# Category lookups with a stationary table in four column strips, attention products in row strips, and late ids folded into the bias

### What does this kernel compute?

```
def _attention_pool(seq, tgt, w1, b1, w2, b2):
    t = jnp.broadcast_to(tgt[:, None, :], seq.shape)
    cat = jnp.concatenate([seq, t, seq - t, seq * t], axis=-1)
    h = jax.nn.relu(cat @ w1 + b1)            # 96 hidden numbers an item
    logits = h @ w2 + b2
    w = jax.nn.softmax(logits, axis=1)
    return jnp.sum(w * seq, axis=1)
...
cand = jnp.concatenate([emb_item_id[cand_item_id], emb_item_cat[cand_item_cat]], axis=-1)
exp_seq = jnp.concatenate([emb_item_id[exp_item_id], emb_item_cat[exp_item_cat]], axis=-1)
ipv_seq = jnp.concatenate([emb_item_id[ipv_item_id], emb_item_cat[ipv_item_cat]], axis=-1)
exp_out = _attention_pool(exp_seq, cand, att_w1, att_b1, att_w2, att_b2)
ipv_out = _attention_pool(ipv_seq, cand, att_w1, att_b1, att_w2, att_b2)
x = jnp.concatenate([num_feat1[:, None], num_feat2[:, None], user, cand, exp_out, ipv_out], axis=1)
h = jax.nn.relu(_bn_eval(x @ fc1_w + fc1_b, ...))     # 200
h = jax.nn.relu(_bn_eval(h @ fc2_w + fc2_b, ...))     # 80
y = sigmoid(h @ fc3_w + fc3_b - log(1 / score - 1))
```

### Which lines change?

- The lookups turn round: the table parts (128 rows x 32 columns, bf16) are stationary and the one-hot columns stream, in four strips of 32 output partitions, one for each 32 lanes. All 50 positions are looked up this way, in four blocks of 12, 12, 13 and 13 positions, and the three parts are added up in PSUM. The output is already transposed; ScalarE copies it for the products, and VectorE transposes it in 32x32 blocks back into the item rows for the pooling.
- Two one-hot buffers hold a block each, and every one of the 32 chunks of a group (4 blocks x 8 table chunks) has its own count on a semaphore.
- The hidden products are split into a category part (32 rows of the array, four strips with four candidates) and an id part (64 rows, two halves). The id part covers the first 24 positions as the difference to the last item; the last item's share is in the bias. Positions from 24 on get id products only if some lane of the group needs them.
- Id rows are transposed in pairs, 12 transposes of 128x128 a group in place of 50 of 128x96.
- The gathers of categories are dropped; id rows from 24 on are gathered all 26 or not at all.
- The four hidden sets, the logits, the weights and the one-hot chunks are interleaved anew on TensorE, ScalarE and VectorE.

The core of the diff (removed lines are left out, since the kernel before is shown above; the order of the calls in a round stands behind the functions, TensorE first, VectorE last; constants: HEAD 24, HALF 12, REST 13, STRIPS 4, COLS 4, LANES 32, CC 8, NCH 32, AHEAD 16):

```diff
+BLOCKS = [(0, HALF), (HALF, HALF), (HEAD, REST), (HEAD + REST, REST)]
...
+                def lookups(lo, hi):
+
+                    if last_one:
+                        return
+                    for n in range(lo, hi):
+                        m, c = n // CC, n % CC
+                        a, w = BLOCKS[m]
+                        if c == 0 and not (first and m < 2):
+                            pe.wait_ge(cat_moved, NBLK * g + m - 1)
+                            pe.nop(nofuse=True)
+                        pe.wait_ge(onehot_ready, NCH * g + n + 1)
+                        pe.nop(nofuse=True)
+                        for k in range(PARTS):
+                            for r in range(STRIPS):
+                                s = slice(r * LANES, (r + 1) * LANES)
+                                last = nc.tensor.matmul(
+                                    cp[m % 2][s, 0:w * LANES], cat_parts[:, c, k, :],
+                                    onehot[m % 2][:, c, 0:w * P].rearrange("p (l x) -> p l x", x=P)[:, :, s],
+                                    start=(c == 0 and k == 0), stop=(c == CC - 1 and k == PARTS - 1))
+                        last.then_inc(chunk_used, 1)
+
+                def hidden(i):
+
+                    if first:
+                        return
+                    pe.wait_ge(w_ready, COLS * b + i + 1)
+                    pe.nop(nofuse=True)
+                    if i == 0:
+                        pe.wait_ge(cat_kept, NBLK * (b + 1))
+                        pe.nop(nofuse=True)
+                        pe.wait_ge(tp_taken, (NF + NR) * (b + 1))
+                        pe.nop(nofuse=True)
+                    else:
+                        pe.wait_ge(hid_ready, GB * b + COLS * i)
+                        pe.nop(nofuse=True)
+                    def columns(r, lo, end):
+                        return hb[r][0:D, 0:ROW].rearrange("d (q l) -> d q l", l=LQ)[:, :, lo:end]
+
+                    def begin_cats(lo, end, stop):
+                        for r in range(STRIPS):
+                            s = slice(r * D_CAT, (r + 1) * D_CAT)
+                            nc.tensor.matmul(columns(r, lo, end), w_cat[s, i, :], catT[v][s, i::COLS, lo:end],
+                                             start=True, stop=stop)
+
+                    def add_ids(r, h, turned_ids, lo, n, stop):
+                        s = slice(h * D_ID, (h + 1) * D_ID)
+                        return nc.tensor.matmul(columns(r, lo + h * n, lo + (h + 1) * n), w_id[s, COLS * r + i, :],
+                                                turned_ids[s, r * LANES + i:(r + 1) * LANES:COLS, :], start=False, stop=stop)
+
+
+                    begin_cats(HEAD, LQ, True)
+                    with pe.If_cmp(reach[v], 1, "IS_EQ"):
+                        begin_cats(HEAD, LQ, False)
+                        for x in range(2):
+                            pe.drain()
+                            for r in range(STRIPS):
+                                add_ids(r, (r + x) % 2, restT, HEAD, REST, x == 1)
+                        pe.drain()
+                    begin_cats(0, HEAD, False)
+
+                    for r in (0, 2):
+                        add_ids(r, 0, idT, 0, HALF, False)
+                        add_ids(r + 1, 1, idT, 0, HALF, False).then_inc(half_added, 1)
+                    for r in (0, 2):
+                        pe.wait_ge(half_added, 2 * COLS * b + 2 * i + r // 2 + 1)
+                        pe.nop(nofuse=True)
+                        add_ids(r + 1, 0, idT, 0, HALF, True)
+                        add_ids(r, 1, idT, 0, HALF, True).then_inc(hid_put, 1)
...
+                    for i in range(PAIRS):
+                        for h in range(2):
+                            l = i + h * HALF if i < HALF else HALF + i + h * REST
+                            c = 2 * (i % 2) + h
+                            last = nc.tensor.matmul(pool_sums[c * m:(c + 1) * m, :], lane_sel[:, l, :],
+                                                    rows[v][:, i, h * D:(h + 1) * D], start=(i < 2), stop=(i >= PAIRS - 2))
+                        if i % PC == PC - 1:
                             last.then_inc(chunk_pooled, 1)
...
+                def turn_pairs(f, i0, n):
+                    for i in range(n):
+                        last = nc.tensor.transpose(fill_of(f)[:, i, :], rows[u][:, i0 + i, D_CAT:D_CAT + 2 * D_ID], ident[:, :])
+                    return last
...
+                    seen = 0
+                    for f, (i0, n) in enumerate(HEAD_FILLS):
+                        while SPARED[seen][0] < HALF + i0 + n:
+                            with pe.If(needed > SPARED[seen][0]):
+                                wait_for_gathered(seen)
+                            with pe.Else(), pe.If_cmp(overwritten[u][seen], 1, "IS_EQ"):
+                                wait_for_filled(seen)
+                            seen += 1
+                        turn_pairs(f, i0, n).then_inc(tp_put, 1)
+                    assert seen == len(SPARED) - 1
+                    with pe.If(needed > HEAD):
+                        pe.reg_mov(reach[u], 1)
+                        wait_for_gathered(seen)
+                        for f, (i0, n) in enumerate(REST_FILLS):
+                            if NF + f >= STRIPS:
+                                pe.wait_ge(tp_taken, (NF + NR) * g + NF + f - STRIPS + 1)
                                 pe.nop(nofuse=True)
...
+                lookups(0, 1)
+                if not first and not second:
+                    gather_pooled(g - 2)
+                lookups(1, 5)
+                hidden(0)
+                lookups(5, 7)
+                if not last_one and not final:
+                    turn_indices(g + 1)
+                lookups(7, 9)
+                hidden(1)
+                add_logits(0)
+                lookups(9, 13)
+                hidden(2)
+                add_logits(1)
+                lookups(13, 17)
+                hidden(3)
+                add_logits(2)
+                lookups(17, 20)
+                add_logits(3)
+                lookups(20, 28)
+                spread_weights()
+                lookups(28, NCH)
+                pool_rows()
+                turn_items()
...
+                def keep_hidden(i):
+
+                    if first:
+                        return
+                    for r in range(STRIPS):
+                        if r % 2 == 0:
+                            act.wait_ge(hid_put, 2 * COLS * b + 2 * i + r // 2 + 1)
+                        if r == 0 and not (second and i < 2):
+                            act.wait_ge(logit_add, COLS * b + i - 1)
+                        act.nop(nofuse=True)
+                        act.activation(hid[:, (STRIPS * i + r) % HB, :], hb[r][0:D, 0:ROW], ACT.Relu,
+                                       bias=tgtT[:, bass.ds(b * GB + COLS * r + i, 1)]).then_inc(hid_ready, 1)
...
+                def keep_items(put, fills, count, f0, dst):
+
+                    for f, (i0, n) in enumerate(fills):
+                        act.wait_ge(put, count * g + f + 1)
+                        act.activation(dst[:, :, i0:i0 + n].rearrange("p x i -> p i x"), fill_of(f0 + f)[:, 0:n, :],
+                                       ACT.Identity, bias=neg_last[:, :]).then_inc(tp_taken, 1)
...
+                def make_onehot(lo, hi):
+
+                    for n in range(lo, hi):
+                        m, c = n // CC, n % CC
+                        a, w = BLOCKS[m]
+                        if n == 0:
+                            dve.wait_ge(cat_spread[u], 16 * (t + 1))
+                        if n % 4 == 0 and not (first and n < AHEAD):
+                            dve.wait_ge(chunk_used, NCH * g + n + 4 - AHEAD)
+                        V.tensor_scalar(onehot[m % 2][:, c, 0:w * P], cat_of[u][:, a * P:(a + w) * P],
+                                        table_row[:, c:c + 1], None, ALU.is_equal).then_inc(onehot_ready, 1)
+
+                def move_cats(n, u, m):
+
+                    a, w = BLOCKS[m]
+                    dve.wait_ge(cat_kept, NBLK * n + m + 1)
+                    if m == 0 and not (isinstance(n, int) and n < 2):
+                        dve.wait_ge(chunk_pooled, NC * (n - 1))
+                    V.transpose(cats_of(u, a, w), cp[m % 2][:, 0:w * LANES]).then_inc(cat_moved, 1)
+
+                def make_weights(i):
+
+                    if not first:
+                        dve.wait_ge(hid_put, 2 * COLS * b + 2 * (i + 1))
+                    V.scalar_tensor_tensor(out=w_cat[:, i, :], in0=prod_cat[:, :],
+                                           scalar=cand_cats[:, bass.ds(g * COLS + i, 1)], in1=wseq_cat[:, :],
+                                           op0=ALU.mult, op1=ALU.add)
+                    for r in range(STRIPS):
+                        last = V.scalar_tensor_tensor(out=w_id[:, COLS * r + i, :], in0=prod_id[:, :],
```

(79 more changed lines are left out.)

600 lines of the change are left out of this document (288 added, 312 removed).

### Where does the old version spend its time?

The page is one execution under the profiler, slowest core; times in us unless marked ns, Lnnn a source line. Parts: engine busy times, 40 slices in busy tenths (PEclk is TensorE's granted clock), DMA queues, the critical chain, the costliest instruction groups (busy, mean ns, idle before and its releaser), DMA issues.

```text
span 5681.9 us, 206913 instructions
## 1 busy us (share of the span) xinstructions
PE 5295.9 (93%) x75160; PEld 3874.7 (68%) x75160; DVE 4519.6 (80%) x14249; ACT 2552.0 (45%) x5022; POOL 3776.0 (66%) x3363
## 2 busy tenths in 40 slices
PE   5999999999999999999999999999999999999998
PEld 4677667667766766776677677667767766776765
DVE  6888878888887888888788888878888887888872
ACT  2444444444444444444444444444444444444443
POOL 7666766666666666666666666776767767667763
PEclk9999999999999999999999999999999999999999
DMA  3333333323333333332333333333333324333431
GB/s 54 51 52 60 52 51 60 51 50 59 53 51 51 60 52 52 51 61 51 51 60 51 51 56 57 51 51 60 51 51 53 60 51 53 61 51 52 52 59 11
DMA packets 173855, 300.32 MB, mean 53 GB/s; under 512 B 103559, under 2 KB 116681, under 8 KB 156745
## 3 DMA queue, kind: packets, MB, share of 16 engines
q0 software_dynamic: 105728, 95.37, 22.3%
q1 hardware_dynamic: 67403, 193.27, 10.2%
HBM read 286.95 MB, written 1.45 MB: 51 GB/s over the span
## 4 chain that ended last, share of the span: by engine, by line
PE 86%; ACT 8%; issue 5%; POOL 1%; DVE 0%; ACTq 0%; DMA 0%; SPq 0%; POOLq 0%; DVEq 0%
PE cp L503 34%; PE hp L487 12%; PE tp L597 12%; PE cp L487 9%; PE lp L457 8%; PE lp L536 5%; PE misc L522 4%; ACT hid L678 4%; ACT seq_area L720 4%; PE hp L630 1%; POOL rows L333 1%; PE misc L545 0%; PE misc L426 0%; PE misc L425 0%; ACTq L678 0%
## 5 line engine op out<-in xcount | busy, mean ns | idle before, releaser
L333 POOL DMA_INDIRECT rows<-in_emb_item_id,idx x2488 | 2797.7, 1124 | 1572.8 <-PE lp L536 852.0
L888 DVE TENSOR_SCALAR onehot<-cat_of,table_row 128x1024 bf16<-128x1024 f16 (+1 forms) x6144 | 2430.8, 464 | 40.5 <-ACT candT L656 35.2
L503 PEld LDWEIGHTS cp<-cat_parts,onehot 128*128 128x128 bf16 x45056 | 2041.4, 98 | 177.3 <-issue 144.7
L503 PE MATMUL cp<-cat_parts,onehot 128*128 128x96 bf16 x45056 | 2134.3, 206 | 10.4 <-DVE rows L899 7.3
L720 ACT ACTIVATE seq_area<-tp 96x512 f32<-96x512 f32 (+1 forms) x1664 | 963.5, 595 | 1771.3 <-PE tp L597 1769.3
L899 DVE TENSOR_REDUCE rows<-cp 128x128 f32<-128x384 f32 x1408 | 772.8, 549 | 695.8 <-PE cp L503 690.7
L597 PE MATMUL tp<-ident,rows 128*96 128x128 f32 x6400 | 961.6, 277 | 180.0 <-issue 117.8
L333 POOL DMA_INDIRECT rows<-in_emb_item_cat,cat_idx x768 | 914.4, 1191 | 229.0 <-issue 218.4
L487 PE MATMUL cp<-seq_area,w_row 96*96 96x400 f32 x2048 | 873.0, 518 | 83.0 <-ACT seq_area L720 81.8
L678 ACT ACTIVATE hid<-cp,tgtT 96x400 f32<-96x400 f32 x1024 | 605.1, 591 | 672.4 <-PE cp L487 660.0
L597 PEld LDWEIGHTS tp<-ident,rows 128*96 128x96 f32 x6400 | 628.6, 126 | 294.7 <-issue 158.2
(11 more groups left out here) (104 smaller groups left out, 1858.0 us busy)
## 6 DMA issues: line engine op xcount, KB each, us to landing
cat_of<-cat_turned SPq DMA_DIRECT2D x128, 1408.0 KB
rows<-in_emb_item_id,idx POOLq DMA_INDIRECT x2488, 2.6
rows<-in_emb_item_cat,cat_idx POOLq DMA_INDIRECT x768
idx_raw<-in_seq_item_id SPq DMA_DIRECT2D x128, 25.0 KB
idx_raw<-in_seq_item_cat SPq DMA_DIRECT2D x128, 25.0 KB
cat_turned<-cat SPq DMA_DIRECT2D x128, 11.0 KB
rows<-in_emb_item_id,idx_fixed POOLq DMA_INDIRECT x16, 3.4
rows<-in_emb_item_cat,idx_fixed POOLq DMA_INDIRECT x16, 2.5
```

The source lines that it names most:

```text
L333: return pool.indirect_dma_start(out=dst, out_offset=None, in_=table, in_offset=bass.IndirectOffsetOnAxis(ap=at, axis=0))
L503: last = nc.tensor.matmul(cp[(NOH * u + j) % 2][:, i * PARTS * D_CAT:(i + 1) * PARTS * D_CAT], onehot[m % OB][:, c, at:at + P], cat_parts[ ...
L888: last = nc.vector.tensor_scalar(onehot[m % OB][:, c, 0:w], cat_of[u][:, lo:lo + w], table_row[:, c:c + 1], None, ALU.is_equal)
```

### What were the times without the change?

| | before |
|---|---|
| median time of 3 runs (lowest to highest) | 5680.69 us (5679.3 to 5686.27) |
| profiled execution: its time, its span | 5683.75 us, 5681.9 us |
| TensorE busy (matmuls) | 5295.9 us (93%) |
| VectorE busy | 4519.6 us (80%) |
| ScalarE busy | 2552.0 us (45%) |
| GpSimd busy | 3776.0 us (66%) |
| granted TensorE clock, whole span | 0.997 |
| HBM read | 286.95 MB |

### Faster or slower?

Change in run time: +9.0%.

The kernel got slower: 6198.55 us (median of 4 runs, 6151.9 to 6225.95) against 5683.48 us of the kernel before, a ratio of 1.0896 with a 95% interval of 1.087 to 1.0921.

What follows compares the result with a forecast made beforehand. The prediction took TensorE to bound the kernel (85% of the chain): from 5,682 us, lookups +290, hidden products -530 and transposes -640 gave 4,800; with 100 to 150 us of waiting it predicted 4,920 us, range 4,500 to 5,350.

Steps and rivals of the forecast that it cites:

- the lookups: TensorE's category lookups: 38,400 streamed columns a group in place of 33,792, at the same rate 2,430 us, +290 us.
- the hidden products: TensorE's hidden products: with row strips side by side and 0.6 us more a set, 1,115 us in all, -530 us.
- the transposes: TensorE's transposes fall from 50 to 12 a group: about 520 us go, -640 us with about half of ScalarE's copies.
- VectorE's busy time: VectorE's work, sums dropped and moves, weights and one-hot columns added: from 4,520 us it stays near 4,500, close behind TensorE.
- the term for waiting: Waiting with two one-hot buffers and 32 hand-offs a group: 100 to 150 us added.
- The work terms: TensorE's forecast changes in work: lookups +290 us, hidden products -530 us, transposes -640 us with ScalarE's copies.
- 0.6 us a set for weight loads and the wait between the pairs: In the hidden products, an estimated 0.6 us added to the 1.6 us a set of four takes to stream.
- One reading: From the logits' strip matmuls: 4,096 x 511 ns is 2,093 us but 450 us busy, so four column strips run side by side.
- The way to slower that was named: Row strips take turns in the hidden products: 4.7 us a set, time about 6,200 us; chance of slower overall 0.13.

### Why was the prediction wrong?

The forecast was 4,920 us, faster than the 5,681 us before; the kernel took 6,199 us.

**The main cause: TensorE ran out of instructions behind jumps over long conditional code, and its clock fell behind the long stops.** The change put a block of 12 products behind a test in each of the four hidden sets of a group, and another one of 13 transposes before the end of the loop. These inputs never enter them. With both taken out of TensorE's program, and all that runs but their tests left as it was, the kernel took 5,510 us in place of 6,199: 689 us, more than the whole 515 us by which the change was slower. With the block in the hidden sets doubled, still never entered, it took 6,657 us. The kernel before, given blocks that are never entered, 48 matmuls long, in its lookups, went from 5,685 to 7,049 us; with blocks of 12 matmuls behind the same tests it took 5,769, so the tests alone are not the cost.

That it is the supply of instructions rests on four readings. The profile shows nothing that the stopped engine waits for (388 us of "issue" ahead of the id products). The stops stand at fixed places of the loop, 8, 11 and 16 matmul records behind three of eight equal jumps; they stayed there when only VectorE's order was changed, and moved when never-run code was added. The back jump of the loop took 2.6 us in the change, 0.47 us once the block before it was gone, and 0.37 us in the kernel before. And the queue that brings instructions moved 15.66 MB with the blocks and 13.58 MB without, with the same 87,194 matmuls. The Trainium skill, in "Runtime: NRT & Kernel Launch", section "Instruction fetch mechanics", says that instructions come in sequential blocks of 256, and that a taken branch to a target outside the blocks at hand has to wait for a fetch. The trace of the kernel before with the long blocks agrees: four of its eight jumps took a median of 1.6 to 3.1 us each, the others 0.36 to 0.43 us. The queue's 15.66 MB in the change came in 956 packets, 16.4 KB each, which fits blocks of one size; how many instructions one holds is not in the trace. At the jumps of the change the trace is less plain. There the jumps took a median of 0.23 us, and TensorE ran 8 to 16 matmul records behind the target before it stopped, so the code at the target was there, and what came late lay behind it.

Length is not all. Blocks of 12 matmuls cost only 12 us behind the hidden products of the kernel before and 84 us in its lookups, and the same length cost 562 us in the change, with its tests. Why, and what decides at which of the equal jumps the stop comes, was not tried by itself and stays open.

**The clock.** The forecast had no term for it. The granted clock was 0.997 before and 0.906 after, which with two levels means that about 19% of the span passed at 1.2 GHz. In one place of the trace, 3.59 us without a matmul at full clock were followed by 3.53 us at 0.52. The logits, the same 4,096 matmul records in both, were busy for 450 us before and 516 us after, and for 450 us again with the long blocks out, at 0.960. What it cost in all can be estimated. By the terms of the forecast (more for the lookups, less for the hidden products and the transposes) TensorE would have been busy for 5,296 + 290 - 530 - 520 = 4,536 us; it was busy for 5,037, which is 501 us more, and 1,005 us of that lay in the stretches at 1.2 GHz. If those would take half the time at 2.4 GHz, the clock accounts for some 500 us, which lie in part in the 689 us of the blocks, since the clock fell behind their stops.

**The second cause: the order on VectorE.** The forecast took VectorE's busy time (4,500 us forecast, 4,311 measured) and concluded that it stays close behind TensorE. It did not follow the order of one round: the sort steps stand between the softmax and the lane selection, and the pooling waits for the selection. With only the sort moved behind the selection the kernel took 5,840 us, 359 us less. With that and the blocks out it took 5,327 us. The two costs overlap by some 180 us (689 + 359 = 1,048 us against 871 together): each alone gave back more than it adds to the other.

**The step that failed** is the term for waiting: "With two one-hot buffers and 32 hand-offs a group, I add 100 to 150 us of waiting". TensorE's idle time rose from 386 to 1,187 us, 801 us more. The waits were not mainly those of the hand-offs: 388 us stood ahead of the id products behind the jumps, and some 220 us behind the loop's back jump. The conditional code was in the diff, and the forecast has no term for it, as it has none for the clock.

**What was right.** The work terms held; by the estimate above, what TensorE was busy beyond them is the clock. The lookups were forecast at 2,430 us: 2,604 measured at a clock of 0.906 and 2,461 with the blocks out. The hidden products were forecast at 1,115 us: 657 + 495 = 1,152, and 619 + 487 = 1,106 with the blocks out. Twelve transposes a group were busy for 254 us, where 50 had taken 962. So row strips do run beside each other: four category products of 400 columns took 495 us / 512 = 0.97 us a set, against 0.80 us for one product alone before. For the two halves of the id products it is less clear: a set of eight products of 96 columns took 657 us / 512 = 1.28 us, where 2.0 ns a column gives 0.8 us side by side and 1.5 us in turns. The forecast's 0.6 us a set for weight loads and the wait between the pairs had no row behind it; with it the set came to 2.2 us, and 0.97 + 1.28 = 2.25 us were measured.

One reading was right without being shown by its numbers. The forecast took it from the logits that column strips run side by side, since 4,096 records of 511 ns make 2,093 us and were busy for only 450. But records overlap without strips too: the lookups before, which have none, left 45,056 records of 206 ns, 9,281 us, in 2,134 us. What shows it is the change's lookups: 49,152 matmuls of 384 or 416 columns took 2,604 us, 53 ns each, where one of 96 columns had taken 47 ns.

**The way to slower that was named** was that row strips take turns, at about 6,200 us. The time came out there by chance, for another reason: the four category strips of a set do not take turns, and a set took 2.25 us, not the 4.7 us of that forecast.

**What is left** between the forecast of 4,920 us and the best variant, with the blocks out and the sort moved, is 372 us in its profiled span of 5,292 us. TensorE was busy for 4,800 us, 264 more than the 4,536 of the forecast's terms; the granted clock of 0.951 means 519 us at 1.2 GHz, half of which, up to 260 us, is an estimate of what that cost. The idle time was 5,292 - 4,800 = 492 us, 108 more than the 4,920 - 4,536 = 384 us that the forecast leaves for it. No run took these rests away.

### What carries over to other kernels?

Count conditional code as instructions that have to be brought, even when no input ever enters it, and look in the trace at what stands behind each long jump and at the loop's back jump; a wait that "nothing" ends, at the same place in every round, is the sign. Where a rare case needs long code, keep it out of the hot loop or make it short, and test its cost by deleting it. Where the trace shows the granted clock falling behind stops, price a stop at more than its length, and follow the order of one round on the second engine, not only its busy time.

### What did the runs show of the hardware that was not expected?

- A jump over some 200 instructions of TensorE that never run (48 matmuls with two matmul and two weight-load records each, and 12 drains) cost 1,364 us / 512 = 2.7 us each in the kernel before, the lost clock and the slower back jump in it; one over some 50 cost 12 us / 512 = 0.02 us behind hidden products and 84 us / 512 = 0.16 us in lookups.
- The back jump of the loop took 0.37 us before, 2.6 us in the change and 3.8 us in the kernel before with the long blocks: in the change it depends on the never-entered block before it, since it fell to 0.47 us with that block out.
- TensorE can run dry behind a jump and not at it: in the change the stops came 8, 11 and 16 matmul records behind the target, each time at the same record.
- A wait that the list books on VectorE can be the back jump: of the change's 229 us of waits for one-hot chunks 175 us stand behind it.
